# Stores issued by ScalarE into its own DMA queue, loads left in SyncE's queue

### What does this kernel compute?

```python
# x: (64, 256, 64, 64) f32
v  = group_norm(x, groups=32, eps=1e-5)
fs = v.reshape(B, 256, 8, 8, 8, 8).mean(axis=(3, 5))       # 8x8 grid of block means
pairs = concat(centre(fs), neighbours3x3(fs))              # (B, 64, 9, 512)
h = relu(pairs @ w1 + b1)
h = relu(h @ w2 + b2)
agg = (h @ w3 + b3).mean(over the 9 neighbours)
out = x + resize_bilinear(agg, (64, 64))                   # same shape as x, f32
```

### What was edited?

The two stores of a step move from SyncE's program to ScalarE's, each at a place of its own in ScalarE's step: the store of tile 1 of image c-2 behind the reading of the first layer, the store of tile 0 of image c-1 behind the squares of tile 1, first half, of image c+1. They wait for the same additions. SyncE keeps the loads and the reloads with their waits. As ScalarE now reaches back to image c-2, every engine has one step more (LAST) and the loop begins one step later (FULL).

```diff
--- before.py
+++ after.py
@@ -139,8 +139,8 @@
         CH = CT * NCH
 
 
-        FIRST, LAST = -2, B - 1 + 1
-        FULL = 2
+        FIRST, LAST = -2, B - 1 + 2
+        FULL = 3
 
         def num(c):
             return c[0] * RING + c[1] if c[0] is not None else c[1]
@@ -202,23 +202,14 @@
                 for t in range(CT):
                     load((None, k), t)
 
-            def store(c, t):
-
-                sp.wait_ge(added, num(c) * CH + NCH * (t + 1))
-                sp.dma_start(out_v[num(c) * CT + t], img[:, slot(c), t, :]).then_inc(store_done[slot(c)][t], 16)
-
             def reload(c, t):
 
                 sp.wait_ge(store_done[slot(c)][t], landed(shifted(c, -RING)))
                 load(c, t)
 
             def step(c):
-                if exists(c, -1):
-                    store(shifted(c, -1), 0)
                 if exists(c, 3) and exists(c, 3 - RING):
                     reload(shifted(c, 3), 1)
-                if exists(c, -1):
-                    store(shifted(c, -1), 1)
                 if exists(c, 4) and exists(c, 4 - RING):
                     reload(shifted(c, 4), 0)
 
@@ -491,6 +482,11 @@
                 nc.scalar.activation(mid[:, cols], rest[:, cols], ACT.Copy, scale=part_sb[:, 1:2]) \
                     .then_inc(mid_made, 1)
 
+            def store(c, t):
+
+                act.wait_ge(added, num(c) * CH + NCH * (t + 1))
+                act.dma_start(out_v[num(c) * CT + t], img[:, slot(c), t, :]).then_inc(store_done[slot(c)][t], 16)
+
             act.wait_ge(consts_set, 2)
 
             def step(c):
@@ -499,6 +495,8 @@
                     middle_part(shifted(c, -1), 1)
                 if exists(c):
                     read_first_layer(c)
+                if exists(c, -2):
+                    store(shifted(c, -2), 1)
                 if exists(c, 1):
                     squares(shifted(c, 1), 0, 1)
                 if exists(c):
@@ -507,6 +505,8 @@
                 if exists(c, 1):
                     read_shift(shifted(c, 1), 1)
                     squares(shifted(c, 1), 1, 0)
+                if exists(c, -1):
+                    store(shifted(c, -1), 0)
                 if exists(c):
                     relu2(c, 0)
                     relu2(c, 1)
```

### Where does the old version spend its time?

The page is one execution under the profiler, slowest core; times in us unless marked ns, Lnnn a source line. Parts: engine busy times, 40 slices in busy tenths (PEclk is TensorE's granted clock), DMA queues, the critical chain, the costliest instruction groups (busy, mean ns, idle before and its releaser), DMA issues.

```text
span 1308.6 us, 19002 instructions
## 1 busy us (share of the span) xinstructions
PE 1070.3 (82%) x4917; PEld 676.7 (52%) x4917; DVE 1190.1 (91%) x706; ACT 929.5 (71%) x1665; POOL 780.6 (60%) x1540
## 2 busy tenths in 40 slices
PE   2788888898988878878878778888798888777885
PEld 1555555555555545445555455555455455454552
DVE  4699999999999999899999989899998999988885
ACT  3787777777777777766777667676676776766771
POOL 0667666766676665565665655566556566565662
PEclk9999989989899998898998998889998999989897
DMA  9999999999999999999999999999999999999997
GB/s 342 426 383 423 429 431 431 429 430 432 431 430 399 415 427 422 401 403 427 424 420 422 403 402 394 391 425 426 426 414 411 414 423 420 413 391 404 413 424 311
DMA packets 38636, 539.22 MB, mean 412 GB/s; under 512 B 4454, under 2 KB 5734, under 8 KB 5734
## 3 DMA queue, kind: packets, MB, share of 16 engines
q1 hardware_dynamic: 38622, 539.05, 99.5%
HBM read 270.60 MB, written 268.44 MB: 412 GB/s over the span
## 4 chain that ended last, share of the span: by engine, by line
DMA 68%; DVE 15%; PE 6%; issue 5%; SPq 3%; POOL 2%; ACT 1%; DVEq 0%; ACTq 0%; POOLq 0%
DMA out_dram<-img 66%; DVE img L255 7%; DVE block_sum L237 7%; DMA img<-x_dram 2%; PE l_ps L341 2%; PE up_ps L356 2%; SPq L184 1%; SPq L198 1%; PE shift_ps L367 1%; ACT junk L432 1%; PE small_ps L315 1%; POOL rest L603 1%; POOL stack L610 1%; PE l_ps L332 0%; POOL h L584 0%
## 5 line engine op out<-in xcount | busy, mean ns | idle before, releaser
L255 DVE SCALAR_TENSOR_TENSOR img<-img,bias_sb,up_ps 128x1024 f32<-128x1024 f32 x512 | 624.8, 1275 | 90.0 <-PE up_ps L356 89.9
L237 DVE TENSOR_REDUCE block_sum<-img 128x64 f32<-128x4096 f32 x128 | 564.9, 4413 | 18.6 <-DMA img<-x_dram 18.6
L432 ACT ACTIVATE junk<-img,shift 128x2048 bf16<-128x2048 f32 x256 | 512.9, 2004 | 15.5 <-ACT shift L422 4.5
L356 PE MATMUL up_ps<-up_sb,stack 120*128 120x512 bf16 x1024 | 313.1, 399 | 91.1 <-POOL stack L610 47.3
L584 POOL TENSOR_TENSOR h<-h 128x256 f32<-128x256 f32 (+2 forms) x384 | 193.7, 504 | 312.4 <-ACT h L470 292.3
L332 PE MATMUL l_ps<-h,w_sb 128*128 128x288 f32 x1024 | 277.4, 414 | 3.9 <-ACT h L461 3.3
L332 PEld LDWEIGHTS l_ps<-h,w_sb 128*128 128x128 f32 x1024 | 189.2, 191 | 83.1 <-ACT h L470 24.6
L572 POOL TENSOR_TENSOR h<-neigh,centre 128x192 f32<-128x192 f32 x384 | 207.4, 577 | 10.6 <-ACT neigh L453 10.0
L367 PE MATMUL shift_ps<-up_sb 120*128 120x510 bf16 x693 | 195.5, 387 | 0.0
L356 PEld LDWEIGHTS up_ps<-up_sb,stack 120*128 120x128 bf16 x1024 | 77.8, 104 | 201.1 <-DVE img L255 105.4
L341 PE MATMUL l_ps<-w_sb,nb_sum 128*120 128x256 f32 x512 | 166.0, 483 | 3.6 <-POOL nb_sum L594 3.6
(11 more groups left out here) (27 smaller groups left out, 630.5 us busy)
## 6 DMA issues: line engine op xcount, KB each, us to landing
img<-x_dram SPq DMA_DIRECT2D x128, 2048.0 KB, 14.7
out_dram<-img SPq DMA_DIRECT2D x128, 2048.0 KB, 19.1
up_sb<-up_w_dram SPq DMA_DIRECT2D x1, 960.0 KB, 11.9
w_sb<-w_dram SPq DMA_DIRECT2D x1, 512.0 KB, 13.1
w_sb<-w_dram SPq DMA_DIRECT2D x2, 256.0 KB, 13.3
group_sb<-group_w_dram SPq DMA_DIRECT2D x1, 128.0 KB, 2.2
bias_sb<-biases_dram SPq DMA_DIRECT2D x1, 3.0 KB, 13.1
part_sb<-part_w_dram SPq DMA_DIRECT2D x1, 0.9 KB, 9.4
```

The costliest lines, as they stand in the source:

```text
L237: nc.vector.tensor_reduce(block_sum[:, slot(c), t, :].rearrange("p (a b) -> p a b", a=GRID), img[:, slot(c), t, :].rearrange("p (a r b s) ...
L255: nc.vector.scalar_tensor_tensor(out=pix, in0=pix, scalar=b3_sb[:, t:t + 1], in1=up_ps[:, q % 2, :], op0=ALU.add, op1=ALU.add).then_inc(ad ...
L356: mm = nc.tensor.matmul(up_ps[:, q % 2, b * 512:(b + 1) * 512], stack[:, slot(c), half * C + t * P:half * C + (t + 1) * P], up_sb[:, pix:p ...
L432: nc.scalar.activation(junk[:], img[:, slot(c), t, part * SQ:(part + 1) * SQ], ACT.Square, bias=shift64[:, slot(c), t:t + 1], scale=-64.0, ...
```

### How long did it take before?

| | |
|---|---|
| time, median of 3 runs | 1312.14 us (1303.84 to 1313.96) |
| profiled execution: time / span | 1310.43 us / 1308.6 us |
| moved by DMA | 539.22 MB, mean 412 GB/s |
| busy: PE / DVE / ACT / POOL | 1070.3 / 1190.1 / 929.5 / 780.6 us |
| DVE, pooling reduction L237 | x128, mean 4413 ns |
| DVE, addition L255 | x512, mean 1275 ns |
| granted TensorE clock, mean | 0.936 of full |

### Faster or slower?

Run time went down by 1.1%.

The changed kernel takes 1296.81 us (median of 4 runs, 1295.34 to 1297.86) against 1312.68 us of the kernel before beside it (1303.84 to 1313.96); the ratio is 0.989, with a 95% interval of 0.986 to 0.993: 1.1% faster, and less scattered. The profiled execution took 1297.86 us, with a span of 1296.0 us.

A forecast was written before the change was run, and what follows sets the result against it. The prediction took the 16 DMA engines as the bound. Holding 431 GB/s would save some 36 us, giving 1272 us; counting an unspecified small part of that, it forecast 1305 us, range 1276 to 1332.

The forecast's parts named there:

- faster by over 1%: Whole kernel: one of three outcomes for the measured time, given a chance of 0.33.
- within 1%: Whole kernel: outcome of a time less than 1% from the kernel before, given a chance of 0.43.
- The DMA engines bound the kernel, and waiting in the queue is worth nothing by itself: All stretches: DMA share 0.99 to 1.01, engines never empty, bytes unchanged, so shorter queue waiting alone saves no time.
- What remains is the rate at which the engines serve the traffic; a small part of 36 us: From 200 to 1250 us: 431 GB/s against about 416 would save some 36 us; only a small part was counted.
- A store was held about 3 us behind a reload: SyncE's queue before: the store leaving at 617.23 us, last addition at 614.3, was held about 3 us by a reload.
- Stores land sooner, loads are issued sooner and take longer: Two queues: stores share engines with loads; before, stores landed 19.1 us after issue and loads 14.7; no new size given.
- ScalarE is hardly held, the start and the end stay: ScalarE: two issues of about 0.35 us an image, 0.7 us in 20 us, off the critical path; fill and end unchanged.
- The way to a slower kernel, reads and writes mixed at 402 GB/s throughout: HBM traffic: interleaved reads and writes make 539 MB take about 1340 us; slower by over 1% had chance 0.24.

### Why was the prediction right, and where it was off?

The forecast was 1305 us with a range of 1276 to 1332; measured were 1296.8 us, 1.1% faster, inside the range. The range also holds the time before (1312.7 us), so lying in it says little, and the outcome fell just into "faster by over 1%", which had been given 0.33, not into "within 1%" with 0.43. A tile below is 2 MB loaded and 2 MB stored; the middle is the time from the landing of store 11 to that of store 118 of 128. Step by step:

- *The DMA engines bound the kernel, and waiting in the queue is worth nothing by itself.* The first half held: the share of the DMA engines stays at 0.93 to 1.01 in every stretch read up to 1200 us, before and after. The second is in keeping with the traces: a finished tile's wait for its store's issue, the store and the reload behind it together took 48.5 us before and 47.3 us after; mainly their parts changed.
- *What remains is the rate at which the engines serve the traffic; a small part of 36 us.* Right in kind, too small in size, and no working stood behind "a small part". This is the term that was mis-sized: the forecast of 1305 us counted some 7 us of it; the middle gave 19.5 us (10.10 to 9.92 us a tile over 107 tiles). The 36 us could not be had, since 431 GB/s is the mean over 16 engines, and the landing waits for the slowest one: with computation running, no kernel measured here ran its middle under 9.92 us a tile, while the plain copy loads and stores a tile in 9.73 us.
- *The main cause.* The kernel got faster because its order of issue changed. In the kernel before SyncE issued a reload and a store together each time a store had landed, and from 400 us on the packets of all engines grew long in bursts (403 to 413 GB/s at full share). With the two parted, most of what the bursts cost is gone: from 800 to 1225 us tiles landed every 10.16 us before and every 9.94 us after. They can be parted by two queues (9.92 us a tile with 4.6 tiles in flight, and with 3.6, when each reload was made to wait for one more store), and nearly as well inside the single queue: with the order loosened alone, so that SyncE waited for the store two places back, the middle took 9.93 us a tile and the kernel 1301.4 us beside 1308.4. So the second queue is one remedy, and not a source of bandwidth: copies without computation took 1253.7 us with one queue and 1252.0 us with two.
- *What of the order it is* is argued and not shown. The loosened single queue also had more tiles in flight (4.7 against 3.4), and the two queues with 3.6 in flight were two queues. That either more depth or a second queue is enough, whether pairs are issued or not, isn't excluded: no run kept one queue at 3.4 tiles with the pairs parted, or at 4.7 with the pairs kept. Nor is the pair enough alone: from 295 to 390 us the kernel before issued pairs and ran at 430 GB/s. In the single queues the bursts set in when the lag of the slowest engine (its semaphore count behind the fifteenth of the 16 that a transfer makes) stops growing, at 400 us (4 us of lag) before and at 800 us (10.6 us) in the looser order; in the changed kernel they come sparsely from 600 us on, while the lag still grows.
- *A store was held about 3 us behind a reload.* Wrong: it was 14 us. The forecast matched a store to the addition just before it, of the next tile. Stores and additions must be counted from the start, not taken by nearness in time.
- *Stores land sooner, loads are issued sooner and take longer.* Wrong for the stores: they take 28.0 us at the median, after 19.1. They enter the queue 12 us sooner and wait there, so that they land 2.2 us sooner behind the last addition, and the reloads are issued that much sooner. Loads went from 14.7 to 16.0 us, as said.
- *ScalarE is hardly held, the start and the end stay.* True of the steady state (issues of 0.34 us). The start lost 5.6 us, about half of it through the first DMA issue of ScalarE, which took 4.12 us while VectorE was the busiest engine; the end lost 1.2 us.
- *The way to a slower kernel, reads and writes mixed at 402 GB/s throughout.* Didn't come: in four stretches of 100 us between 400 and 1200 us the rate was 423 to 431 GB/s. Put in rows by where one packet ends and the next begins, the packets of 16 KB of the changed kernel fall into 16 rows between 500 and 560 us, and in 84% of the steps within a row the next packet is of the other queue. The Trainium skill, page "DMA: Bandwidth & Descriptors", section "Queues, rings and completion order", says that an engine goes round its queues packet by packet, and the trace agrees in that stretch.

The same page of the Trainium skill, section "Issuing engines are not separate DMA queues", says that issuing from several engines saves only issue time, since all run on the same DMA engines. The copies agree (0.14% apart). The full kernel gained 1.1%, but the single queue with a looser order, which spares no issue and adds no queue, gained 18 of the 19.5 us in the middle, so this gain is one of the order and neither of DMA engines nor of issue time.

Not settled: why the bursts of long packets need computation beside them and cost more in the paired order, and what makes one engine lag. No run here took away one computing engine at a time.

### What carries over to other kernels?

When the DMA share is full and the rate still dips, look at the order of issue; give stores a program of their own, or place waits so that a finished tile never stands behind a reload's wait. Count the landing of a transfer by its last engine: with the order loosened in one queue the mean stood at 431 GB/s (9.73 us a tile) while tiles landed every 9.92 us. And when an order is loosened, read the end apart from the middle: reloads one place later made the end 11.2 us longer (72.5 us against 61.3) and hid more than half of a gain of 18 us in the middle.

### What did the runs show of the hardware?

- With computation running, one of 16 DMA engines was slower: in one queue with the order of issue loosened the last of the 16 counts of a store came 5.05 us behind that of the load before it, and that of a load 4.85 us behind the store (medians, 450 to 700 us), where the other counts took 4.82 to 4.92 us for each. That is 0.2 us a tile, and the pace of the whole kernel. The packets show it by themselves: between 500 and 540 us they fall into 16 rows, in 15 of them every packet of 16 KB takes 611 ns, and in the sixteenth 622 ns on average. In the copy without computation no engine lagged by more than 0.1 us from 200 us on with one queue, 0.4 us with two.
- Its lag against the other fifteen grows and then stops: at 4 to 5 us with 3.4 tiles in flight, at 10.6 us with 4.7 tiles in one queue, at 15 us in the changed kernel.
- Packets of over 700 ns are rare or absent while the lag grows in a single queue (6 from 200 to 390 us in the kernel before, none from 200 to 750 us with the order loosened) and come in bursts afterwards, on all 16 engines.
- The first DMA issue from ScalarE took 4.12 us in the changed kernel and 4.10 us in the kernel with reloads that wait longer, each later one 0.34 us. It isn't so for every first issue: where ScalarE issued the reloads it took 0.40 us, and in the copy with two queues 0.38 us. The cause is open.
